# Four graph layers on one core: the attention scores from one set of eight-column products, 22 tile transposes given to the DMA, and a shorter TensorE loop

### What is the reference?

```python
x = layernorm(x + gnn0(x, adj))       # 2048 nodes, 256 features
x = layernorm(x + gnn1(x, adj))
x = layernorm(x + gnn2(x, adj))
x = layernorm(x + gnn3(x, adj))

def gnn0(H, adj, W, b):               # 8 heads side by side
    return adj @ (H @ W) + b
def gnn1(h, adj, W, a):               # attention, 4 heads of 256
    ht = (h @ W).reshape(N, 4, 256).transpose(1, 0, 2)
    src = einsum('hnd,hd->hn', ht, a[:, :256, 0])      # "s"
    dst = einsum('hnd,hd->hn', ht, a[:, 256:, 0])      # "d"
    e = leaky_relu(src[:, :, None] + dst[:, None, :], 0.01) + adj[None]
    return (softmax(e) @ ht).mean(axis=0)
def gnn2(x, adj, W1, b1, W2, b2):     # two convolutions
    conv = lambda f, W, b: relu(concat([f, adj @ f], -1) @ W + b)
    h = conv(x, W1, b1)
    return relu(conv(h, W2, b2) + h)
def gnn3(x, adj, W):                  # adj + I, scaled by 1/sqrt(degree) on both sides
    return relu(adj_norm @ x @ W)
```

### Which lines change?

- Pass 1: one set of six products with eight columns (s and d of four heads) takes the place of six with four columns for d and six with 128 columns for s. VectorE copies both to `sd`; one f32 product with an identity, after the last tile, turns s into rows (64 x 128), which ScalarE copies to `srow`; GpSimd builds the f32 identity and a mask of heads.
- Passes 3 and 4: of 16 tiles, the first 11 (`EARLY`) are transposed by DMA from the SyncE queue, SBUF to SBUF, each one waited for before the next is issued; TensorE's transposes and ScalarE's copies of them go. Tiles 11 to 15 stay as they were. The projection stands before step 14 of a tile instead of step 10.
- TensorE's loop over the attention groups has one group in its body and six turns, instead of two groups and three turns.

```diff
+        sd = sb("sd", [P, 2, H, T], F32)
+        dall = sd[:, 1, :, :].rearrange("p h t -> p t h")
...
+        EARLY = T - R - 1
+        def by_pe(k, t):
+            return k * T + t if k < 3 else 3 * T + (k - 3) * (T - EARLY) + t - EARLY
+        def by_dma(k, t):
+            return 16 * ((k - 3) * EARLY + t + 1)
...
         # SyncE
-            sp.dma_start(s_dram, srow).then_inc(s_srow, 16)
+            sp.dma_start(s_dram.rearrange("h (t p) -> (h t) p", p=P), srow).then_inc(s_srow, 16)
...
+            for k in (3, 4):
+                sp.wait_ge(s_w, k * T)
+                for t in range(EARLY):
+                    sp.wait_ge(s_lo, k * T + t + 1)
+                    sp.dma_start_transpose(xt[:, t, :].rearrange("p (c i) -> p c i", c=2 * K2),
+                                           xs[:, t % R, :, :].rearrange("p q f -> p (q f)")).then_inc(s_td, 16)
+                    sp.wait_ge(s_td, by_dma(k, t))
...
         # ScalarE
-                if k == 1:
-                    nc.scalar.activation(srow[:, at(t * P, P)], b[0:H, P:2 * P], ACT.Copy, scale=1 / WS)\
-                      .then_inc(s_ph, 1)
-                    return
...
+            act.wait_ge(s_turn, 1)
+            act.wait_ge(s_wl, 3)
+            nc.scalar.activation(srow, ps[0:SROWS, 7, 0:P], ACT.Copy).then_inc(s_sr, 1)
...
-            lagged(3)
-            lagged(4)
+            for k in (3, 4):
+                tiles(act, 0, EARLY - EARLY % R, lambda t, u: take_p(k, t, u))
+                for t in range(EARLY - EARLY % R, EARLY):
+                    take_p(k, t, t % R)
+                lagged(k, EARLY)
...
         # TensorE: project
+                if k > 2 and not (isinstance(t, int) and t >= EARLY):
+                    pe.wait_ge(s_td, by_dma(k, t))
+                else:
+                    pe.wait_ge(s_xt, by_pe(k, t) + 1)
...
                 if k == 1:
                     for n, (a, b, kk) in enumerate(steps):
-                        nc.tensor.matmul(bank[:, 0:H], xpart(a, kk), was[:, b, kk, 1, :],
-                                         start=(n == 0), stop=(n == len(steps) - 1))
-                    for n, (a, b, kk) in enumerate(steps):
-                        ins = nc.tensor.matmul(bank[0:H, P:2 * P], was[:, b, kk, 0, :], xpart(a, kk),
+                        ins = nc.tensor.matmul(bank[:, 0:2 * H], xpart(a, kk),
+                                               was[:, b, kk, :, :].rearrange("p s h -> p (s h)"),
                                                start=(n == 0), stop=(n == len(steps) - 1))
...
         # TensorE: rest
-                        if j == T // 4 and prep:
+                        if j == T // 4 and prep and knext < 3:
                             transpose(knext, t - R - 1, (u - 1) % R)
-                        if j == T // 2 + 2 and prep:
+                        if j == (T - 2 if knext in (3, 4) else T // 2 + 2) and prep:
                             project(knext, t - R - 1, (u - 1) % R)
...
             pe.wait_ge(s_c, 2 * T)
-            values(3, 3)
+            pe.wait_ge(s_idf, 1)
+            nc.tensor.matmul(ps[0:SROWS, 7, 0:P], sd[:, 0, :, :].rearrange("p h t -> p (h t)"), ident_f[:, :],
+                             start=True, stop=True).then_inc(s_turn, 1)
+            values_half(3, 3, 0)
+            pe.wait_ge(s_sr, 1)
+            values_half(3, 3, 1)
...
-            groups(pe, group, lambda p: None)
+            group(0, 0, 0)
+            with pe.Fori(0, H - 1) as c:
+                with pe.Fori(0, 2) as i:
+                    group(c * 2 + i + 1, c + i, None)
+            group(GROUPS - 1, H - 1, 1)
...
         # VectorE: take, split, the cap of s
                 if k == 1:
-                    nc.vector.tensor_scalar(tile_of(dall, t), b[:, 0:H], 1 / WS, None, ALU.mult).then_inc(s_c, 1)
+                    dve.wait_ge(s_w, t + (k * T + 1))
+                    nc.vector.tensor_scalar(sd[:, :, :, at(t, 1)].rearrange("p s h a -> p (s h a)"), b[:, 0:2 * H],
+                                            1 / WS, None, ALU.mult).then_inc(s_c, 1)
                     return
...
-                    dve.wait_ge(s_t, t + (k * T - R + 1))
+                    if k < 3:
+                        dve.wait_ge(s_t, t + (k * T - R + 1))
+                    elif isinstance(t, int) and (t < R or t >= EARLY + R):
+                        dve.wait_ge(s_t, by_pe(*((k, t - R) if t >= R else (k - 1, t + T - R))) + 1)
+                    else:
+                        dve.wait_ge(s_td, by_dma(k, t - R))
...
-            nc.vector.tensor_tensor(dsel[0:H, :], dmb[0:H, :], ident[0:H, 0:H], ALU.mult).then_inc(s_dsel, 1)
+            nc.vector.tensor_tensor(dsel[0:SROWS, :], dmb[0:SROWS, :], head_of[0:SROWS, :], ALU.mult)\
+              .then_inc(s_dsel, 1)
...
-            nc.vector.tensor_scalar(srow, srow, dcol[0:H, :], 0.0, ALU.add, ALU.max).then_inc(s_cap, 1)
+            dve.wait_ge(s_sr, 1)
+            nc.vector.tensor_scalar(srow, srow, dcol[0:SROWS, :], 0.0, ALU.add, ALU.max).then_inc(s_cap, 1)
```

More of the change, by code:

```diff
@@ L70, in graph_stack @@
         ident = sb("ident", [P, P], F16)
+        ident_f = sb("ident_f", [P, P], F32)
+        head_of = sb("head_of", [P, H], F32)
         stat = sb("stat", [P, R, 6], F32)
@@ L92, in graph_stack @@
         was = sb("was", [P, 2, K2, 2, H], F16)
-        dall = sb("dall", [P, T, H], F32)
+        sd = sb("sd", [P, 2, H, T], F32)
+        dall = sd[:, 1, :, :].rearrange("p h t -> p t h")
         dmx = sb("dmx", [P, H], F32)
@@ L132, in graph_stack @@
         w2bf = part(r_flat, (4 * D, 8 * D), F32, "p (s k f) -> p k s f", s=2, k=K2)
-        srow = r_flat[0:H, :]
+        SROWS = H * T
+        srow = r_flat[0:SROWS, 0:P]
         prod = part(a_flat, (2 * CH, 2 * CH + H * D), F32, "p (h f) -> p h f", h=H)
@@ L150, in graph_stack @@
         s_t, s_xt = sem("s_t"), sem("s_xt")
+        s_td = sem("s_td")
         s_w, s_ph, s_c = sem("s_w"), sem("s_ph"), sem("s_c")
@@ L159, in graph_stack @@
         s_srow = sem("s_srow")
+        s_idf, s_hs, s_turn, s_sr = sem("s_idf"), sem("s_hs"), sem("s_turn"), sem("s_sr")
         ld_rho = [sem(f"ld_rho{i}") for i in range(2)]
@@ L287, in take_t @@
             def take_t(k, t, u):
-                act.wait_ge(s_t, t + (k * T + 1))
+                act.wait_ge(s_t, by_pe(k, t) + 1)
                 nc.scalar.activation(tile_of(xt, t), tbank[u % 2], ACT.Copy).then_inc(s_xt, 1)
@@ L324, in one @@
                     take_t(k, t, u)
-                    take_p(k, t, u)
+                    if k != 1:
+                        take_p(k, t, u)
                 tiles(act, first, T, one)
@@ L356, in _ @@
                 take_t(1, t, t % R)
-                if t == 0:
-                    act.wait_ge(s_wl, 3)
-                take_p(1, t, t % R)
                 if t in casts_after:
@@ L451, in transpose @@
                 if not (isinstance(t, int) and k == 0 and t < 2):
-                    pe.wait_ge(s_xt, t + (k * T - 1))
+                    pe.wait_ge(s_xt, by_pe(k, t) - 1)
                 for c in range(2 * K2):
@@ L462, in project @@
                     pe.wait_ge(s_wl, 1)
-                pe.wait_ge(s_xt, t + (k * T + 1))
+                if k > 2 and not (isinstance(t, int) and t >= EARLY):
+                    pe.wait_ge(s_td, by_dma(k, t))
+                else:
+                    pe.wait_ge(s_xt, by_pe(k, t) + 1)
                 if not (isinstance(t, int) and k == 0 and t < 2):
@@ L664, in take @@
             def take(k, t, u):
-                dve.wait_ge(s_ph, t + (k * T + 1))
                 b = ps[:, 6 + u % 2, :]
                 if k == 1:
-                    nc.vector.tensor_scalar(tile_of(dall, t), b[:, 0:H], 1 / WS, None, ALU.mult).then_inc(s_c, 1)
+                    dve.wait_ge(s_w, t + (k * T + 1))
+                    nc.vector.tensor_scalar(sd[:, :, :, at(t, 1)].rearrange("p s h a -> p (s h a)"), b[:, 0:2 * H],
+                                            1 / WS, None, ALU.mult).then_inc(s_c, 1)
                     return
+                dve.wait_ge(s_ph, t + ((k - (k > 1)) * T + 1))
                 hi = pset[k % 2][:, at(t, 1), 0, 0:D].rearrange("p a f -> p (a f)")
@@ L874, in _ @@
                   .then_inc(s_shift, 1)
-            nc.vector.tensor_tensor(dsel[0:H, :], dmb[0:H, :], ident[0:H, 0:H], ALU.mult).then_inc(s_dsel, 1)
+            dve.wait_ge(s_hs, 3)
+            nc.vector.tensor_tensor(dsel[0:SROWS, :], dmb[0:SROWS, :], head_of[0:SROWS, :], ALU.mult)\
+              .then_inc(s_dsel, 1)
             dve.wait_ge(s_dsel, 1)
-            nc.vector.reduce_sum(dcol[0:H, :], dsel[0:H, :], axis=AX.X).then_inc(s_dcol, 1)
+            nc.vector.reduce_sum(dcol[0:SROWS, :], dsel[0:SROWS, :], axis=AX.X).then_inc(s_dcol, 1)
             dve.wait_ge(s_dcol, 1)
-            dve.wait_ge(s_ph, 2 * T)
-            nc.vector.tensor_scalar(srow, srow, dcol[0:H, :], 0.0, ALU.add, ALU.max).then_inc(s_cap, 1)
+            dve.wait_ge(s_sr, 1)
```

(10 more changed lines are left out.)

### What did one profiled run look like?

How to read it: one execution, slowest core, us unless ns; L and a number is a source line. 1 busy time by engine, 2 the same in 40 slices (tenths; PEclk the granted TensorE clock), 3 DMA queues, 4 the chain that set the end, 5 groups by cost and what they waited for, 6 DMA issues and landing times.

```text
span 721.1 us, 17244 instructions
## 1 busy us (share of the span) xinstructions
PE 702.1 (97%) x6208; PEld 581.2 (81%) x6208; DVE 531.6 (74%) x991; ACT 419.9 (58%) x578; POOL 142.3 (20%) x229
## 2 busy tenths in 40 slices
PE   5989999999999999999999999999999999999996
PEld 4878864588888888888888888866777778888885
DVE  5888437999898989989898998996442325874564
ACT  6545236897988889798898979644311221334000
POOL 3965422000100000000000001532011102332222
PEclk9999999999999999999999999999999999999999
DMA  8976001000303012030300303000000000000011
GB/s 321 411 278 268 0 2 60 0 2 30 60 17 73 2 34 55 29 58 15 72 0 29 58 0 60 1 1 1 1 1 2 0 1 1 1 1 1 31 45 44
DMA packets 12407, 37.26 MB, mean 52 GB/s; under 512 B 1092, under 2 KB 7108, under 8 KB 10180
## 3 DMA queue, kind: packets, MB, share of 16 engines
q1 hardware_dynamic: 9784, 28.74, 10.7%
q0 software_dynamic: 2016, 7.34, 5.4%
q10 hardware_dynamic: 560, 0.52, 0.2%
HBM read 27.13 MB, written 2.13 MB: 41 GB/s over the span
## 4 chain that ended last, share of the span: by engine, by line
PE 88%; DVE 8%; POOL 1%; ACT 1%; issue 1%; DMA 1%; SPq 0%; POOLq 0%; DVEq 0%; ACTq 0%
PE ps L495 15%; PE ps L496 15%; PE ps L631 14%; PE ps L633 14%; PE ps L632 14%; PE ps L486 8%; PE ps L586 5%; PE ps L454 2%; DVE ring_hl L911 2%; DVE ring_a L906 2%; PE ps L479 1%; DVE x L693 1%; DVE stat L687 1%; DMA x<-in_x 1%; POOL ring_a L1034 0%
## 5 line engine op out<-in xcount | busy, mean ns | idle before, releaser
L633 PE MATMUL ps<-arena,ring_hl 128*128 (+1 forms) x1024 | 279.6, 273 | 0.0
L631 PE MATMUL ps<-arena,ring_hl 128*128 (+1 forms) x1024 | 278.8, 272 | 0.4 <-DVE ring_hl L911 0.4
L632 PE MATMUL ps<-arena,ring_hl 128*128 (+1 forms) x1024 | 278.6, 272 | 0.0
L495 PE MATMUL ps<-arena,adj 128*128 128x256 f16 (+1 forms) x1024 | 231.4, 272 | 0.5 <-issue 0.5
L496 PE MATMUL ps<-arena,adj 128*128 128x256 f16 x1024 | 231.5, 273 | 0.0
L906 DVE SCALAR_TENSOR_TENSOR ring_a<-rho,gam,ring_a 128x1024 f32<-128x1024 f32 x128 | 163.9, 1281 | 18.0 <-ACT ring_a L391 18.0
L405 ACT ACTIVATE ring_hl<-ring_a 128x1024 f16<-128x1024 f32 x128 | 135.2, 1056 | 45.3 <-PE ps L633 31.0
L911 DVE TENSOR_TENSOR ring_hl<-ring_a,ring_hl 128x1024 f16<-128x1024 f32 x128 | 156.1, 1220 | 6.0 <-ACT ring_hl L405 5.8
L391 ACT ACTIVATE ring_a<-adj,shift 128x1024 f32<-128x1024 bf16 x128 | 145.5, 1138 | 0.0
L495 PEld LDWEIGHTS ps<-arena,adj 128*128 (+1 forms) x1024 | 99.9, 98 | 18.1 <-issue 0.7
L496 PEld LDWEIGHTS ps<-arena,adj 128*128 (+1 forms) x1024 | 99.5, 97 | 15.4
(11 more groups left out here) (87 smaller groups left out, 596.0 us busy)
## 6 DMA issues: line engine op xcount, KB each, us to landing
arena<-in_adj SPq DMA_DIRECT2D x16, 1024.0 KB, 8.5
x<-y POOLq DMA_DIRECT2D x14, 512.0 KB, 5.3
rho<-s_scratch SPq DMA_DIRECT2D x8, 512.0 KB, 3.7
out_x<-x SPq DMA_DIRECT2D x16, 128.0 KB, 1.7
x<-in_x SPq DMA_DIRECT2D x3, 512.0 KB, 7.0
arena<-in_L_gnn_W SPq DMA_DIRECT2D x1, 1024.0 KB, 17.2
arena<-in_L_gnn_a SPq DMA_DIRECT2D x1, 1024.0 KB, 19.1
rho<-in_L_gnn_W SPq DMA_DIRECT2D x2, 512.0 KB, 10.0
```

The source lines that it names most:

```text
L495: nc.tensor.matmul(ps[:, bank, 0:width], lhs, pp[:, j, 0, 0:width], start=(j == 0), stop=False)
L631: nc.tensor.matmul(acc, hi, v_hi, start=(jt == 0), stop=False)
L632: nc.tensor.matmul(ps[:, b, 0:D], hi, v_lo, start=False, stop=False)
L633: ins = nc.tensor.matmul(acc, lo, v_hi, start=False, stop=(jt == T - 1))
```

### How fast was the old version?

| | before |
|---|---|
| median of 3 runs | 722.75 us (722.46 to 722.77) |
| the profiled execution | 722.91 us, span 721.1 us |
| TensorE matmul busy | 702.1 us, 97% |
| VectorE / ScalarE / GpSimd busy | 74% / 58% / 20% |
| chain of waits, share of TensorE | 88% (VectorE 8%) |
| granted TensorE clock | 0.998 |

### What was expected?

TensorE, busy 97% of the span, was taken to bound the kernel, so work leaving its queue leaves the time: 722.75 - 6.9 - 5.1 - 0.7 + 0.3 + 0.8 = 711.1 us, range 707 to 720.

### Faster or slower?

The edit saved 1.5% of the run time.

The changed kernel took 711.88 us (median of four runs, 711.21 to 715.12), the kernel before 722.61 us beside it: a ratio of 0.9852, 95% interval 0.9834 to 0.9869, so 1.5% faster. The forecast was 711.1 us.

A forecast was written before the change was run, and what follows sets the result against it.

The forecast's parts named there:

- 6.9 us of products: Pass 1: six 128-column products, 0.43 us a tile, leave TensorE's queue in 16 tiles, saving 6.9 us.
- The 0.7 us that TensorE waits behind the cap of s: After pass 1: the cap, 1.27 us on 4 partitions, spreads over 64, so TensorE's 0.69 us wait goes, saving 0.7 us.
- The f32 product and three more loop turns: TensorE's queue: one added f32 product and three added loop turns cost an estimated 0.3 us from the matmuls' spacing.
- 5.1 us, less 0.8 for the late projection: Passes 3 and 4: four transposes, 0.23 us a tile, leave 22 tiles, saving 5.1 us; 0.8 us allowed at the tails.
- VectorE's later take: Late projection moves VectorE's take behind a tile's end; VectorE has slack, four banks stand between; 0.8 us allowed.
- A transposing DMA: Passes 3 and 4: expected 2 to 4 us each, fitting in a tile of 4.2 us in pass 4.
- The case on the other side: Passes 3 and 4: 6 us DMA transposes fall behind, TensorE waits 23 us, about 734 us; slower given 0.13.
- The loop of half the length: TensorE's attention loop: its three added turns counted only within the 0.3 us cost shared with the f32 product.

### Why was the prediction right, and what it missed?

The kernel went from 722.61 to 711.88 us, a ratio of 0.9852 (0.9834 to 0.9869); 711.1 us had been forecast. The main cause is the one that was forecast: TensorE bounds the kernel (97% busy, 86% of the chain of waits after the change), and 11.3 us of its busy time went. Pass 1 became 7.06 us shorter and the passes 3 and 4 together 4.35 us. But the forecast held only together with the shorter loop over the attention groups, whose effect it did not see: with the longer loop the same change took 727.87 us. That it is the queue, and not the copies and waits on the other engines that left with it, was shown by putting back TensorE's work alone, with results that nobody reads: four transposes in each of the 22 tiles brought the kernel to 715.90 us, and six 128-column products in each of the 16 tiles of pass 1 to 717.82 us, though ScalarE still made no copies for it. By the stages this gives back 4.6 us in passes 3 and 4 and 6.7 us in pass 1.

Point by point:

- Pass 1 was to save 6.9 us of products: right in kind, low in size. The time from one tile of pass 1 to the next fell by 0.50 us (4.45 to 3.95), not 0.43, since the eight-column products take 0.15 us to the next instruction where the four-column ones, with the long ones behind them, took 0.22. Over 16 tiles this is 8.0 us.
- The 0.7 us that TensorE waits behind the cap of s were to go: this step missed. The cap did shrink, from 1.27 to 0.28 us, but the wait went only from 0.69 to 0.58 us. VectorE has the maximum's input ready 7 us earlier in the new kernel, but GpSimd ends its work of pass 1 only 4.4 us earlier, and VectorE now waits for GpSimd's maximum over the partitions: it started 1.85 us after its input was complete, 5.64 us after GpSimd's last work. Where VectorE was slower, with the long products put back on TensorE in a version with pass 1 changed and the long loop, the maximum started 0.14 us after its input and 5.95 us after GpSimd's last work, and TensorE did not wait at all. So GpSimd needs some 5.6 us ahead of this instruction, and before the change they lay hidden under a wait of 6.68 us. What it does in them was not tried.
- The f32 product and three more loop turns were to add 0.3 us: the product takes 0.37 us of the queue, and the turns nothing that the attention's 325.14 us show. One tile of pass 1 lost 0.5 us as well (4.46 us where its neighbours take 3.95), in a pause around its six products that nothing here explains. With the wait's 0.1 us this makes 8.0 - 0.4 - 0.5 + 0.1 = 7.2 us, close to the stage's measured 7.06; the forecast came to 7.3 for it. That these agree so well is in part luck: the products saved 1.1 us more than forecast, and the wait and the pause took about as much back.
- Passes 3 and 4 were to save 5.1 us, less 0.8 for the late projection: 2.43 and 1.92 us, 4.35 in all against 4.3. A tile of pass 3 went from 5.05 to 4.83 us and one of pass 4 from 4.41 to 4.19 us. At 0.22 us in each of 22 tiles this is 4.8 us and not 5.1, and most of what is then missing is the first DMA of pass 4, which cost TensorE a wait of 0.4 us. So hardly anything was lost to VectorE's later take, for which the 0.8 us had been set aside; that the sum came out is luck in this term.
- A transposing DMA was to take 2 to 4 us and fit in a tile: it landed in 2.4 us, far inside 4.2. The case on the other side, a transpose of 6 us that falls behind, did not come. It has a small edge: in one execution with this part alone in the kernel, a transpose took 3.8 us and TensorE waited 1.8 us for it. That kernel gained 3.3 us by the medians (interval 1.7 to 4.9) where 4.3 were expected; that the late transpose makes this difference is not shown, as the execution was the slowest of five.
- The loop of half the length counted as a small cost in the sum. This was the real gap in the argument. The attention takes 325.14 us with the long loop in the kernel before and with the short one in the changed kernel, but without the short loop the same change takes 727.87 us, a ratio of 1.0059 to the kernel before: slower. With the long body TensorE stops at both back branches, for some 2 and 4 us each, and then runs at about half clock for some 4 us at a time; the attention took 341.4 us. With pass 1 alone changed the same happened: 343.8 us for the attention and 734.25 us in all.

Why the long loop stalls there and not in the kernel before: TensorE's code ahead of it is shorter after the change of pass 1, and so the loop lies in another place. When, with pass 1 alone changed, six unread products a tile made that code as long as before, but for two instructions, the long loop ran without a stall and the kernel took 722.73 us. These products also gave pass 1 its old time back, so it is the fetches of instructions, more than this run, that point to the place of the code. The queue that carries instructions moved 50 packets in both kernels that stall, 33 in the kernel before and in the one with the code lengthened again, 29 in the changed one. The packets are 16 KB each (0.82 MB in 50). The extra 17 lie in the second and third turn of the loop, between 256 and 431 us, a stretch in which the kernel before fetches no instructions at all. So the body was fetched again as a whole in each of the two turns, 8 or 9 packets a turn; TensorE stood still only around the first two of them, and the others came while it worked.

The Trainium skill, page "Runtime: NRT & Kernel Launch", section "Instruction fetch mechanics", describes this: a taken branch whose target is not in the current window of two pages has to fetch it by DMA before it goes on, and TensorE's instruction memory holds 128 KiB, filled in blocks of 16 KiB, 256 instructions each. The traces agree with the refetch and with the block size. With the window of two pages they do not agree: in the kernel before, a body of more than six such blocks by the estimate below turned twice with no packet of instructions. An estimate from that page: the long body has 768 matmuls with 768 weight loads and some 110 waits and others, about 1,650 instructions or 6.4 blocks of 8, so that it touches seven or eight blocks, by where it begins; the short one touches at most five. The 8 or 9 packets measured in a turn that stalls fit this. No run here shows which blocks were held, and only two places of the long loop were tried. Nor was it tried what makes the stops as long as they are: during the longer one the DMA engines were 93% busy, almost all of it with the attention's output, which leaves as a group ends.

The clock: while TensorE stood still at the back branch its granted clock fell to 0.5, which is 1.2 GHz, and stayed there in the stretch of 3.8 us behind the stop; it was 0.74 on average in the next 4 us and 1.00, 2.4 GHz, in the 4 us after those. So with pass 1 alone changed, stops of 6.6 us cost 9.3 us at each branch (18.66 over two branches).

### What carries over to other kernels?

Where one engine is busy 97% of the time, sum the starts of what leaves its queue, and test it by putting that work back with results that nobody reads. When code ahead of a long loop gets shorter or longer, look at the loop's back branches and at the packets of the instruction queue: the same loop can fit in one place and be fetched again in another, which here cost more than the whole gain. A body of half the length ran without a stop here, with the code ahead of it short and with six more unread products a tile in it, and the attention took the same 325.14 us wherever its stage can be told apart. Before counting a saved wait as gained, look for the engine that was hidden behind it, as GpSimd was here.

### What was not expected of the hardware?

- A loop of 768 matmuls ran without a gap in one place of the code, and with stops of 2.2 and 4.4 us at each back branch in another, where its whole body was fetched again in each turn.
- GpSimd's maximum over the partitions started no sooner than 5.6 us behind its other work in any of the kernels, even with its input ready for 1.85 us, though the instruction itself shows 0.39 us.
- A DMA transpose of a 128x512 f16 tile from SBUF to SBUF lands in 2.4 us by the median (at most 3.8), and its issue takes 1.2 us of SyncE's queue.
